# Attention output leaves PSUM through ScalarE and is divided by its sum on GpSimd

### Which function is being tuned?

```python
attn = jnp.einsum('bikgd,bjkd->bkgij', qg, k) * scale
attn = jnp.where(causal, attn, jnp.finfo(dt).min)
p = jax.nn.softmax(attn.astype(jnp.float32), axis=-1).astype(dt)
out = jnp.einsum('bkgij,bjkd->bikgd', p, v).reshape(b, t, H * D)
return out @ Wo
...
x = x + _layernorm(_L0_attn_ref(_layernorm(x), ...))
```

### Which lines change?

The drain of `oT` is split for stages 0 to 14: ACT copies the whole 128x512 PSUM tile to SBUF as f32 (`otok`, two buffers), which frees `misc`; GpSimd then raises the sums to the power -1 and multiplies into `att`. The transposition of `att` waits for GpSimd by a new semaphore `att_ready`. Stage 15 stays on DVE.

```diff
# gpsimd_stage1
+                elif it[0] == "oT":
+                    s = it[1]
+                    qb, g = divmod(s, G)
+                    o = otok[s % 2][:].rearrange("p (t r d) -> p t r d", t=TB, r=R)
+                    pool.wait_ge(S["misc_drained"], misc_no[it] + 1)
+                    if s >= 2:
+                        pool.wait_ge(S["att_ready"], s - 1)
+                    if g == 0 and qb >= 2:
+                        pool.wait_ge(S["misc_full"], misc_no[("aT", qb - 2)] + 1)
+                    link(nc.gpsimd.tensor_tensor(rsum_p[s % 2][:], o[:, :, :, DH], minus_one[:], ALU.pow))
+                    nc.gpsimd.tensor_tensor(
+                        att[qb % 2][:, :, R * DH * g:R * DH * (g + 1)].rearrange("p t (r d) -> p t r d", r=R),
+                        o[:, :, :, 0:DH], rsum_p[s % 2][:].unsqueeze(3).broadcast_to([P, TB, R, DH]), ALU.mult
+                    ).then_inc(S["att_ready"], 1)
...
# vector_stage1
-                elif kind == "oT":
+                elif kind == "oT" and it[1] == NS - 1:
...
# scalar_stage1
+                elif kind == "oT" and it[1] < NS - 1:
+                    s = it[1]
+                    act.wait_ge(S["misc_full"], misc_no[it] + 1)
+                    if s >= 2:
+                        act.wait_ge(S["att_ready"], s - 1)
+                    cp(otok[s % 2][:], misc).then_inc(S["misc_drained"], 1)
...
# tensor_stage1
                 elif kind == "aT":
                     b = it[1]
+                    pe.wait_ge(S["att_ready"], min(G * (b + 1), NS - 1))
```

More of the change, by code:

```diff
@@ L474, in sandwich_kernel @@
         att = [sb(r2, f"att{i}", [P, TB, D], BF16) for i in range(2)]
+        otok = [sb(r2, f"otok{i}", [P, B], F32) for i in range(2)]
+        rsum_p = [sb(r2, f"rsum_p{i}", [P, TB, R], F32) for i in range(2)]
+        minus_one = sb(r2, "minus_one", [P, TB, R], F32)
         attT = sb(r2, "attT", [P, KC, B], BF16)
@@ L491, in sandwich_kernel @@
                 "negmax_ready pv_done o_evac "
-                "misc_full misc_drained "
+                "misc_full misc_drained att_ready "
                 "x1_ready "
@@ L628, in gpsimd_stage1 @@
                         link(nc.gpsimd.memset(minus_half[:], -0.5))
+                        link(nc.gpsimd.memset(minus_one[:], -1.0))
                         pool.wait_ge(S["xn_ready"], 1)
@@ L802, in vector_stage1 @@
                     link(nc.vector.reciprocal(rsum[:], o[:, :, :, DH]))
-                    if g == 0 and qb >= 2:
-                        dve.wait_ge(S["misc_full"], misc_no[("aT", qb - 2)] + 1)
                     nc.vector.tensor_tensor(
```

### Where does the old version spend its time?

How to read it: one execution, slowest core, us unless ns; L and a number is a source line. 1 busy time by engine, 2 the same in 40 slices (tenths; PEclk the granted TensorE clock), 3 DMA queues, 4 the chain that set the end, 5 groups by cost and what they waited for, 6 DMA issues and landing times.

```text
span 902.4 us, 13877 instructions
## 1 busy us (share of the span) xinstructions
PE 750.4 (83%) x5252; PEld 477.4 (53%) x5252; DVE 614.5 (68%) x1112; ACT 520.0 (58%) x689; POOL 387.3 (43%) x422
## 2 busy tenths in 40 slices
PE   2766787777767778878788998799999999999993
PEld 1443333333323323233257776687778788778882
DVE  5798877999979999998325774767855554452211
ACT  1465668677887578888973545545424434433332
POOL 3005487008700322000024756548558566656763
PEclk9898769899989799999999999999999999999997
DMA  4000101000000000100000100041011011011000
GB/s 104 1 1 3 47 1 48 1 2 1 25 24 1 1 1 1 47 2 1 1 1 1 46 24 24 1 164 46 25 53 65 1 48 47 24 48 47 24 0 23
DMA packets 18417, 23.21 MB, mean 26 GB/s; under 512 B 2960, under 2 KB 16784, under 8 KB 17328
## 3 DMA queue, kind: packets, MB, share of 16 engines
q1 hardware_dynamic: 18352, 22.34, 7.5%
HBM read 20.17 MB, written 2.16 MB: 25 GB/s over the span
## 4 chain that ended last, share of the span: by engine, by line
PE 48%; DVE 30%; ACT 11%; issue 6%; POOL 3%; SPq 1%; DMA 0%; ACTq 0%; POOLq 0%; DVEq 0%
DVE pmax L778 17%; ACT pexp L865 5%; PE pair L1489 5%; PE pair L1491 5%; PE pair L1490 5%; PE pair L1452 4%; PE pair L993 4%; PE pair L1453 4%; PE pair L1454 4%; PE pair L975 3%; PE tail L1012 2%; PE pair L1483 2%; PE pair L1484 2%; DVE pmax L773 1%; PE tail L1522 1%
## 5 line engine op out<-in xcount | busy, mean ns | idle before, releaser
L778 DVE TENSOR_REDUCE pmax<-pair 128x2 f32<-128x1024 f32 (+2 forms) x290 | 304.3, 1098 | 34.8 <-PE pair L975 21.1
L865 ACT ACTIVATE pexp<-pair 128x1024 bf16<-128x1024 f32 x273 | 272.7, 1022 | 74.6 <-PE pair L999 37.3
L1326 DVE TENSOR_TENSOR act<-act,pair 128x512 f32<-128x512 f32 x96 | 65.8, 685 | 183.0 <-ACT act L1239 182.7
L1170 POOL TENSOR_TENSOR hid<-act,hid 128x512 fp32r<-128x512 f32 x96 | 125.3, 1306 | 127.4 <-ACT hid L1211 127.4
L993 PE MATMUL pair<-qmt,kz 64*128 64x512 bf16 (+3 forms) x640 | 120.4, 376 | 44.0 <-DVE pmax L778 35.8
L975 PE MATMUL pair<-kz,qt 64*128 64x512 bf16 (+3 forms) x640 | 123.6, 388 | 33.2 <-ACT pexp L865 17.7
L1211 ACT ACTIVATE hid<-act 128x512 fp32r<-128x512 f32 x96 | 60.5, 630 | 142.7 <-POOL act L1199 118.3
L1199 POOL TENSOR_TENSOR act<-act,wb 128x512 f32<-128x512 f32 x64 | 88.2, 1379 | 47.0 <-DVE act L1326 47.0
L665 POOL TENSOR_TENSOR sdb<-veb,half 128x4 bf16<-128x4 bf16 x12 | 12.3, 1024 | 223.1 <-DVE veb L709 223.1
L1239 ACT ACTIVATE act<-pair 128x512 f32<-128x512 f32 x96 | 56.9, 593 | 69.2 <-PE pair L1491 40.0
L993 PEld LDWEIGHTS pair<-qmt,kz 64*128 64x128 bf16 x640 | 35.8, 95 | 110.2 <-issue 96.2
(11 more groups left out here) (206 smaller groups left out, 1413.1 us busy)
## 6 DMA issues: line engine op xcount, KB each, us to landing
wb<-router_rows SPq DMA_DIRECT2D x8, 1024.0 KB, 4.7
stage<-in_wg SPq DMA_DIRECT2D x8, 256.0 KB, 2.6
stage<-in_wu SPq DMA_DIRECT2D x8, 256.0 KB, 2.9
stage<-in_wd SPq DMA_DIRECT2D x8, 256.0 KB, 5.1
out_x<-x SPq DMA_DIRECT2D x4, 512.0 KB, 2.9
x<-in_x SPq DMA_DIRECT2D x4, 256.0 KB, 3.2
stage<-in_w1t SPq DMA_DIRECT2D x2, 512.0 KB, 3.9
stage<-in_w3t SPq DMA_DIRECT2D x2, 512.0 KB, 3.8
```

The costliest lines, as they stand in the source:

```text
L778: ins = nc.vector.tensor_reduce(pmax[s % 2][:, R * t + pr:R * t + pr + 3:2, c], ps[:, :, at:at + w], AX.X, ALU.max)
L865: nc.scalar.activation(pexp[n % PEXP][:, :, 0:w], pair[score_no[it] % 3][:, :, 0:w], ACT.Exp, scale=DH ** -0.5).then_inc(S["exp_done"], 1)
L1170: g.tensor_tensor(hid[n % 3][1][:], act_s[n % 3][:], hid[n % 3][0][:].bitcast(F32), ALU.subtract).then_inc(S["lo_done"], 1)
```

### What were the times without the change?

| what | before |
|---|---|
| time, median of 3 runs | 906.14 us (903.21 to 906.6) |
| profiled execution, its own time | 904.9 us |
| its span | 902.4 us |
| PE, DVE, ACT, POOL busy, whole span | 83%, 68%, 58%, 43% |
| DVE busy in the stretch 350 to 400 us | 48.23 of 50 us |
| ACT busy in the same stretch | 43.30 of 50 us |
| POOL busy in the same stretch | 0.00 us |
| POOL busy, 50 to 100 and 100 to 150 us | 21.08 and 36.23 us |
| chain of waits, 50 to 430 us: DVE maxima, line 778 | 38.8% |
| the same: ACT exponentials, line 865 | 9.1% |

### What was expected?

The prediction took DVE to bound the attention: -5 us (DVE relief) + 1.5 (ACT copies) + 3 (waits in blocks 1 and 2) + 6 (block 0) = +5.5 us, so 911.5 us, range 902 to 920.

### Did it help?

Run time went up by 1.2%.

The changed kernel took 915.70 us (914.53 to 917.32, 4 runs), against 904.75 us for the kernel before on the same chip (903.21 to 906.6, 4 runs): a ratio of 1.0125, 95% interval 1.0097 to 1.0153, or 11.3 us slower by that ratio (0.0125 x 904.75). 915.5 us is the span of the profiled execution (its own time is 917.32 us), against 902.4 before.

What follows compares the result with a forecast made beforehand.

Steps and rivals of the forecast that it cites:

- The cost of the division on GpSimd: On GpSimd in each moved stage: sixteen powers take 2.9 us by slope, the multiply about 0.75 us.
- The queue in front of it: In block 0, GpSimd's in-order list puts two 3.8 us divisions behind decay's end near 104 us; aT near 111, not 102.8.
- What queued work hides: During PE's waits before aT: queued work hides two of 8 us in block 0, half of 3 us each in blocks 1, 2.
- The relief of DVE: In attention, 15 stages lose reciprocal and multiply, 10.1 us; DVE ends roughly half the chain, so 5 us gained.
- The ACT copies: In attention, a 596 ns copy per stage, 8.9 us in all; ACT ends about a seventh of the chain: 1.5 us lost.
- The strongest way to the other side: Power under 1.5 us, decay's delay absorbed, DVE's whole 10 us counting less the ACT copies: about 899 us.

### Why the prediction had the right sign and too small a size

The change made the kernel 11.3 us slower (1.25%, interval 0.97 to 1.53%), and the main cause is shown: TensorE waits for GpSimd ahead of the transposition of the attention result (aT), three times, 11.25, 3.54 and 3.55 us. With the four divisions that feed those waits (of stages 2, 3, 7 and 11) put back on DVE and eleven left on ACT and GpSimd, no wait for GpSimd was left and the kernel took 900.1 us, 0.66% less than the kernel before (interval 0.35 to 0.97%). Part of that gain over the kernel before is clock: among runs at a mean granted clock of 0.949 or more the medians are 898.8 and 902.4 us. The loss of the change against this kernel, 14 us among runs at a like clock and some 17 by the ratios, is far beyond it.

The forecast was 911.5 us: 5 us gained by the relief of DVE, 1.5 lost by the copies on ACT, 3 and 6 by waits for GpSimd in blocks 1 and 2 and in block 0.

- **The cost of the division on GpSimd** was forecast at 2.9 us for the power, from a slope over two and four elements, and 0.75 us for the multiply. They took 2.92 and 0.62 us. The size is right, the close hit in part luck: the slope used, 0.14 us an element, gives 2.7 us and not 2.9. The Trainium skill, GPSIMD Engine Reference, section 3.1 (Elementwise), counts about 2.6 cycles an element for a two-input add: at 1.2 GHz an estimate of 555 ns for the multiply, which the trace's 619 ns roughly bears out. The same count would give sixteen powers 35 ns and a start; the measured 2,917 ns decides there.
- **The queue in front of it** was forecast too: GpSimd works through its list in order, `decay` ends behind the first two divisions, and the first aT would come near 111 us instead of 102.8. It came at 113.14, since `decay`, which begins after the division of stage 1, ended at 105.7 us and not at 104: it was put back by all of that division's 3.5 us. Right in kind, 2 us short.
- **What queued work hides** is the step that failed. The forecast let queued score tiles hide 2 of 8 us in block 0 and half of 3 us in each of blocks 1 and 2, so that 9 us of waiting counted. In the trace nothing was hidden: PE idles 18.3 us in these three places, and from the last turning back of a block's results (oT) to its aT 10.5, 3.1 and 3.1 us more pass than in the kernel before, 16.7 together. In the first wait DVE and ACT show 0.00 us of work for the ten microseconds from 103 to 113, since they work on what PE hands them and PE's list has the transposition next. Putting the divisions of stages 2 and 3 back alone, which takes away the wait of 11.25 us, was worth 1.07% of the time, some 9.7 us; those of stages 7 and 11 as well another 0.84%, some 7.6 us, for two waits of 3.3 and 3.6 us (8.6 and 5.6 us among runs at a like clock). Each wait of the engine that feeds the others cost about its length.
- **The relief of DVE** was forecast at 5 of 10.1 us, half. With the division of fifteen stages left out, 7.9 us less on DVE, the kernel took 1.07% less (interval 0.64 to 1.49%), some 9.7 us. That is more than DVE was spared, and the granted clock carries a good part of it: of the kernel before, the seven runs at a mean clock of 0.949 to 0.955 took 900.0 to 902.6 us, and the seven at 0.933 to 0.940 took 907.2 to 910.8. The three runs without the division at 0.952 to 0.959 took 895.7 to 898.0; by the medians, 902.4 and 895.8, they are 6.7 us below the former, at a clock still a little higher. In the seven stages in which both traces have the same clock, 1.7 us are gained for 3.7 us spared, a little under half. So the forecast's half is not refuted: the traces give a little under it, and the medians 6.7 us or less.
- **The ACT copies** were forecast at 1.5 us lost (a seventh of 8.9 us is 1.3). With fifteen such copies added to the kernel before, it took 905.5 against 906.05 us, a ratio of 0.9988 (0.9961 to 1.0016): nothing that shows.

So one term carries the miss: the waits were sized at 9 us and stood at 16.7, 5 us of it by what was thought hidden and most of the rest by the late end of `decay`. With 16.7 us for them, nothing for the copies and the forecast's own 5 us for the relief, the sum is +11.7 us, against 11.3 measured. The closeness of that sum is no proof of the relief's size, which the runs give only roughly. The strongest way to the other side, a cheap power and a `decay` whose delay is absorbed, failed on both counts.

### What carries over to other kernels?

Moving work to an idle engine isn't priced by that engine's busy share, but at each place where its result is needed: how long after the input is ready does the consumer come, and what stands ahead in the helper's list. Where the consumer is the engine that feeds the others, count the whole wait, with nothing hidden: here 16.7 us of longer waiting cost 14 to 17 us. What the busy engine is spared counts for less than its length: here about half. Leave on the fast engine the few items with an early deadline, and move the others: here eleven of fifteen could move, and the kernel took 900.1 us against 906.05 before (3.6 us less among the runs at the higher clock).

### What did the runs show of the hardware?

- The power on GpSimd grows by the element: 0.73 us for two a partition, 1.01 us for four (in bf16) and 2.92 us for sixteen, about 156 ns for each further one from two to sixteen ((2.92 - 0.73) / 14), while a multiply over 256 elements took 0.62 us. On DVE the reciprocal of the same sixteen took 0.25 us.
- While PE idled in the changed kernel's first wait its granted clock went from 0.86 (103 to 105 us) to 0.50 (105 to 113), and it still stood at 0.50 from 113 to 117 us, when PE was at work again. The trace agrees with the Trainium skill, TensorE: Matmul & The Clock Gate, section "What's actually happening", which gives 1.2 GHz as the array's clock when it has been idle. The kernel before, too, has a stretch of ten microseconds at 0.50, from 116 to 126 us, with PE busy for 9.23 of them; the kernel without the division and the one with four divisions back have 1.00 in their like stretches. Shortly before it fell PE had two idle gaps of 1.04 and 1.06 us, and the kernel without the division has the same two gaps and kept 1.00. What made the clock fall in the one and not in the other was not found.
